# Node stage and message stage of a graph network joined into one program, with h kept on the chip, an index ring of six quads and earlier table fills

### What does this kernel compute?

```python
def reference(x, src, dst, edge_attr_64, edge_weight, kernel, bias, eW1, eb1, eW2, eb2, nW1, nb1, nW2, nb2, gamma, beta):
    # layer 0: weighted sum over the neighbours, a linear layer, relu, residual, norm
    agg = segment_sum(edge_weight[:, None] * x[dst], src, num_segments=N)
    h = layernorm(x + relu(agg @ kernel + bias))
    # layer 1: edge messages, sum by destination, node update
    m = relu(concat([h[src], h[dst], edge_attr], 1) @ eW1 + eb1) @ eW2 + eb2
    s = segment_sum(m, dst, num_segments=N)
    u = relu(concat([h, s], 1) @ nW1 + nb1) @ nW2 + nb2
    return layernorm(h + (layernorm(h + u) * gamma + beta))
```

### What was edited?

The node stage becomes the head of the message program. h stays in the space of `M`, and its transpose takes the place of `aggd`, so hT and h are neither stored nor loaded; the bias eb1 becomes a 97th row of the message matmul, so B is stored without it. A goes ahead of B in the order of products, both through a ring of six tiles, and gathers wait for A alone. Node chunks have 1, 2, 3, 4, 5, 5 and 5 blocks, and ScalarE normalizes them. To find room, the message stage has 22 gather buffers for 24, 8 tiles of destination rows for 16, one copy of `sst` for two, and its squares are formed in `lhs`. In the first program the ring of indices has six quads for three, all three fills are issued at the start, five of the seven early degree blocks move into the loop behind, and ScalarE issues two of the first four window loads.

```diff
-    NGAT = 24
+    NGAT = 22
+    ND_Q = 2
-    FILL = 2
+    FILL = 8
-        HEAD_DB = 7
-        deg_at = {2 + (b - HEAD_DB) * 3 // 2: b for b in range(HEAD_DB, NDB)}
+        HEAD_DB = 2
+        deg_at = {2 + (b - HEAD_DB) * 6 // 5: b for b in range(HEAD_DB, NDB)}
-            r, s, t = k % 2, 4 * (k % 3), ND + 4 * k
+            r, s, t = k % 2, 4 * (k % IQ), ND + 4 * k
...
-            if k >= 3:
+            if k >= IQ:
                 for j in range(4):
-                    dve.wait_ge(q_add[s + j], 16 * (k // 3))
+                    dve.wait_ge(q_add[4 * (k % 3) + j], 16 * ((k - IQ) // 3 + 1))
...
+                        for r in range(TABLES):
+                            fill(r)
                         for b in range(NB):
                             act.wait_ge(s_xmm, b + 1)
...
-                            if b in fill_after:
-                                fill(fill_after[b])
...
                         for i in range(NI):
                             xk_group(i)
-                            for b in range(*((0, 0), (0, 1), (1, 3), (3, 5), (5, HEAD_DB))[i]):
-                                degree(b)
+
+                        for b in range(HEAD_DB):
+                            degree(b)
...
+        for n in (1, 2, 3, 4, 5, 5, 5):
+            parts.append((sum(x for _, x in parts), n))
+        for b in range(NB):
+            ab_ops.append(("A", b))
+            if b % 2 and b >= 3:
+                ab_ops.append(("B", (b - 3) // 2))
+        ab_ops += [("B", b) for b in range((NB - 3) // 2, NB)]
...
+                            for i, (z, b) in enumerate(ab_ops):
+                                c = part_of[b]
+                                if z == "A" and b == parts[c][0] and 1 <= c < NPC - 2:
+                                    chunk(c + 2)
+                                sp.wait_ge(n_ev, i + 1)
+                                sp.dma_start((A_d if z == "A" else B_d)[b * P:(b + 1) * P, :], ring[:, i % NR, :]).then_inc(n_st[i % NR], 16)
+                            for r in range(NR):
+                                sp.wait_ge(n_st[r], stored["B"][r])
...
+                            for r in range(NR):
+                                pool.wait_ge(n_st[r], stored["A"][r])
                         for t in range(n_tiles):
+                            if first_pass and t == NGAT - 4:
+                                pool.wait_ge(n_ab, 2 * NB)
...
+                        def norm(b):
+                            act.activation(h[:, b, :], h[:, b, :], ACT.Identity, bias=shift[:, i, z:z + 1],
+                                           scale=rstd[:, i, z:z + 1]).then_inc(n_h, 1)
+                        def transposed(b):
+                            act.copy(aggd[:, b, :], ps_t[:, b % 2, 0:2 * P]).then_inc(n_tc, 1)
+                        def evacuated(i):
+                            act.copy(ring[:, i % NR, :], ps_p[:, i % 4, :]).then_inc(n_ev, 1)
...
-                            pe.matmul(ps_p[:, t % 4, :], lhs[0:SW + EA, t % (4 * NQ), :], rhs[0:SW + EA, b % 8, :],
+                            pe.matmul(ps_p[:, t % 4, :], lhs[0:SW + EA + 1, t % (4 * NQ), :], rhs[0:SW + EA + 1, b % 8, :],
...
-                                src = (hT if q < 2 else aT)[:, i, q % 2, 0:n * P]
+                                src = aggd[:, u:u + n, q * P:(q + 1) * P] if q < 2 else aT[:, i, q % 2, 0:n * P]
```

More of the change, by code:

```diff
@@ L201, in build @@
         n_w = sem("n_w")
[L202 to L209, removed]
+        wab = sb(ctx, "wab", [P, 4, HID])
+        wa, wb = wab[:, 0:2, :], wab[:, 2:4, :]
+        aggd = sb(ctx, "aggd", [P, NB, D])
+        M = sb(ctx, "M", [P, NB, DM])
+        flat = M.rearrange("p h c -> p (h c)")
+        PARTS = 2 * TABLES * BPI * D
+        sumT = flat[:, 0:4 * NP].rearrange("p (q n) -> p q n", q=4)
+        h = flat[:, 4 * NP:4 * NP + NB * D].rearrange("p (b c) -> p b c", c=D)
         first_layer = ExitStack()
         bias = sb(first_layer, "bias", [P, D])
+        base_i = sb(first_layer, "base_i", [P, NG], I32)
+        base = sb(first_layer, "base", [P, NG])
+        first_b = sb(first_layer, "first_b", [P, n_tiles])
+        src_c = sb(first_layer, "src_c", [P, n_tiles])
         tri = sb(first_layer, "tri", [P, P])
@@ L315, in build @@
         KT = DM // P
-        FW = TR // P // FILL * D
-        fill_after = {1: 0, 3: 1, 12: 2}
+        IQ = 6
+        FP = 104
+        FW = TR // FP // FILL * D
         clear_after = {6: 0, 10: 1, 13: 2, 16: 3, 18: 4, 21: 5}
@@ L428, in _ @@
                             for j in range(4):
+                                if k == 0 and j >= 2:
+                                    continue
                                 g = sum_tiles[sum_of[t + j]][0]
@@ L644, in fill @@
                         def fill(r):
-                            act.dma_start(table[r].rearrange("(p a n) c -> p a (n c)", p=P, a=FILL),
-                                          zeros[:, None, :].broadcast_to([P, FILL, FW])).then_inc(s_tables[r], 16)
+                            act.dma_start(table[r].rearrange("(p a n) c -> p a (n c)", p=FP, a=FILL),
+                                          zeros[0:FP, None, :].broadcast_to([FP, FILL, FW])).then_inc(s_tables[r], 16)
                         def cleared(j):
                             act.copy(M[:, ZV + j, :], M[:, 0, :]).then_inc(s_m, 1)
+                        for r in range(TABLES):
+                            fill(r)
                         for j in (9, 10, 11):
@@ L692, in turned @@
                             act.copy(mt[:, u % 3, 0:n], ps_k[:, u % 2, 0:n]).then_inc(d_mt, 1)
+                        act.wait_ge(m_tab0, 3)
+                        for g in range(NI):
+                            act.wait_ge(s_xst[g], 16)
+                        for j in (2, 3):
+                            g = sum_tiles[sum_of[ND + j]][0]
+                            at = act.snap(act.value_load(mbase_i[0:1, g:g + 1], min_val=0, max_val=NP - W) * D)
+                            act.dma_start(win[j * SW:(j + 1) * SW, 0, :],
+                                          xk_f[bass.ds(at, SW * D)].rearrange("(n c) -> n c", c=D)).then_inc(q_win[0], 16)
                         act.wait_ge(s_const, CONST_STEPS)
@@ L828, in _ @@
                                 pool.wait_ge(s_tables[table_of[i]], 16)
-                            pool.indirect_dma_start(table[table_of[i]][:, :], bass.IndirectOffsetOnAxis(ap=idx[:, s:s + 1], axis=0),
+                            pool.indirect_dma_start(table[table_of[i]][:, :], bass.IndirectOffsetOnAxis(ap=idx[:, i % (4 * IQ):i % (4 * IQ) + 1], axis=0),
                                                     msg[:, s, :], None, compute_op=ALU.add).then_inc(q_add[s], 16)
@@ L1009, in over_windows @@
                     one_pass()
-        dense_sum.close()
         over_windows(neighbour_pass, pass_sems, 0, NWN)
         first_layer.close()
-        n_half = sem("n_half")
-        n_in = sems("n_in", TABLES)
-        n_x = sem("n_x")
+        n_in = sems("n_in", 2)
         n_acc = sem("n_acc")
-        n_sum = sem("n_sum")
+        n_sq = sem("n_sq")
         n_var = sem("n_var")
         n_rs = sem("n_rs")
+        n_nm = sem("n_nm")
         n_h = sem("n_h")
@@ L1212, in build @@
-        aggregate.close()
-        node_weights.close()
-        nw1 = sb(ctx, "nw1", [P, 4, HID])
-        w2 = sb(ctx, "w2", [P, 4, D])
+        n_ev = sem("n_ev")
+        NR = 6
+        n_st = sems("n_st", NR)
+        parts = []
+        for n in (1, 2, 3, 4, 5, 5, 5):
+            parts.append((sum(x for _, x in parts), n))
+        NPC = len(parts)
+        part_of = [c for c, (u, n) in enumerate(parts) for _ in range(n)]
+        ab_ops = []
+        for b in range(NB):
+            ab_ops.append(("A", b))
+            if b % 2 and b >= 3:
+                ab_ops.append(("B", (b - 3) // 2))
@@ new lines, in build @@
+        ab_ops += [("B", b) for b in range((NB - 3) // 2, NB)]
+        assert sorted(ab_ops) == sorted([(z, b) for z in "AB" for b in range(NB)])
+        stored = {z: [max([16 * (i // NR + 1) for i, op in enumerate(ab_ops) if op[0] == z and i % NR == r], default=0)
+                      for r in range(NR)] for z in "AB"}
+        wts = sb(ctx, "wts", [P, 8, HID])
+        nw1 = wts[:, 0:4, :]
+        w2 = wts[:, 4:6, :].rearrange("p a (b n) -> p (a b) n", n=D)
+        nw2 = wts[:, 6:8, :].rearrange("p a (b n) -> p (a b) n", n=D)
@@ L1221, in build, with gat @@
         nb2 = sb(ctx, "nb2", [P, D])
-        sumT = sb(ctx, "sumT", [P, 4, NP])
+        gathers = ExitStack()
+        gatA = sb(gathers, "gatA", [P, NGAT - 4, HID])
+        def gat(t):
+            i = t % NGAT
+            return gatA[:, i, :] if i < NGAT - 4 else wab[:, i - NGAT + 4, :]
         m_tab = sem("m_tab")
@@ L1250, in message_sum @@
                 rhs = sb(st, "rhs_m" + tag, [P, 8, HID])
-                drow = sb(st, "drow_m" + tag, [SW, 4 * NQ, P], I32)
-                sq = sb(st, "sq_m" + tag, [SW, 4, 2 * P])
```

(174 more changed lines are left out.)

233 lines of the change are left out of this document (26 added, 207 removed).

### What did one profiled run look like?

The page is one execution under the profiler, slowest core; times in us unless marked ns, Lnnn a source line. Parts: engine busy times, 40 slices in busy tenths (PEclk is TensorE's granted clock), DMA queues, the critical chain, the costliest instruction groups (busy, mean ns, idle before and its releaser), DMA issues. The chain is left out here.

```text
span 1371.8 us, 21858 instructions
## 1 busy us (share of the span) xinstructions
PE 1143.7 (83%) x4757; PEld 519.1 (38%) x4757; DVE 789.1 (58%) x2211; ACT 662.5 (48%) x1643; POOL 799.2 (58%) x673
## 2 busy tenths in 40 slices
PE   5476677786788829967999999999999899699996
PEld 4343333332566614432222222222233333255654
DVE  8388788989533244616555555555566566233454
ACT  2345455445232203325777776777788688111011
POOL 0178888877777704347777776777766563123222
PEclk9778899879899959998999999999999999899998
DMA  8777788778777757959888888888999885212110
GB/s 339 247 116 117 118 134 122 121 108 115 115 117 113 87 170 272 347 196 308 271 262 255 251 256 268 268 260 254 270 287 267 241 265 174 80 53 78 54 41 33
DMA packets 149673, 255.50 MB, mean 186 GB/s; under 512 B 24396, under 2 KB 85965, under 8 KB 148764
## 3 DMA queue, kind: packets, MB, share of 16 engines
q0 software_dynamic: 62512, 136.01, 43.3%
q1 hardware_dynamic: 86060, 107.63, 26.1%
q10 hardware_dynamic: 960, 10.35, 1.9%
HBM read 190.79 MB, written 63.11 MB: 185 GB/s over the span
## 5 line engine op out<-in xcount | busy, mean ns | idle before, releaser
L1307 POOL DMA_INDIRECT gat_ma<-A_scratch,sci x392 | 375.7, 958 | 162.6 <-issue 97.4
L1425 PE MATMUL ps_p_ma<-rhs_ma,lhs_ma 96*128 96x512 f32 x784 | 404.2, 625 | 42.3 <-DVE gat_ma L1329 22.1
L829 POOL DMA_INDIRECT table_scratch<-msg_q,idx_q x204 | 330.0, 1617 | 100.7 <-issue 55.6
L1390 ACT ACTIVATE gat_ma<-gat_ma 128x512 f32<-128x512 f32 x392 | 242.4, 618 | 141.4 <-DVE gat_ma L1329 141.3
L1329 DVE TENSOR_TENSOR gat_ma<-ps_p_ma,gat_ma 128x512 f32<-128x512 f32 x392 | 258.8, 680 | 3.7 <-PE ps_p_ma L1425 3.4
L1425 PEld LDWEIGHTS ps_p_ma<-rhs_ma,lhs_ma 96*128 96x128 f32 x784 | 121.9, 190 | 279.3 <-issue 187.1
L749 PE MATMUL ps_k_d<-kr_d,lw_d 128*128 128x250 f32 (+3 forms) x376 | 153.4, 525 | 74.8 <-DVE M L607 48.9
L1347 DVE TENSOR_TENSOR sumT<-ps_t_ma,sumT 128x128 f32 x264 | 75.0, 284 | 128.6 <-PE ps_t_ma L1444 121.6
L1376 ACT ACTIVATE sq_ma<-drow_ma,nwin 32x128 f32<-32x128 int32 (+1 forms) x264 | 116.0, 440 | 19.5 <-DMA drow_ma<-in_dst_row 19.5
L749 PEld LDWEIGHTS ps_k_d<-kr_d,lw_d 128*128 128x128 f32 x376 | 72.4, 223 | 130.2 <-issue 72.5
L1436 PE MATMUL ps_a_ma<-gat_ma,hot_ma 128*32 128x512 f32 x784 | 104.8, 607 | 3.2 <-ACT gat_ma L1390 3.2
(11 more groups left out here) (152 smaller groups left out, 1367.2 us busy)
## 6 DMA issues: line engine op xcount, KB each, us to landing
rhs_ma<-B_scratch SPq DMA_DIRECT2D x264, 64.0 KB
srow_q<-in_src_row SPq DMA_DIRECT2D x51, 256.0 KB, 4.1
lhs_ma<-in_eaT SPq DMA_DIRECT2D x98, 128.0 KB
table_scratch<-M ACTq DMA_DIRECT2D x3, 3328.0 KB, 17.2
part<-table_scratch SPq DMA_DIRECT2D x15, 640.0 KB, 6.2
win_q<-xk_scratch SPq DMA_DIRECT2D x204, 32.0 KB
A_scratch<-ao SPq DMA_DIRECT2D x25, 256.0 KB, 3.4
B_scratch<-bo SPq DMA_DIRECT2D x25, 256.0 KB, 2.3
```

Source lines behind the costliest of these rows:

```text
L829: pool.indirect_dma_start(table[table_of[i]][:, :], bass.IndirectOffsetOnAxis(ap=idx[:, s:s + 1], axis=0), msg[:, s, :], None, compute_op= ...
L1307: pool.indirect_dma_start(gat[:, t % NGAT, :], None, A_d[:, :], bass.IndirectOffsetOnAxis(ap=sci[:, t:t + 1], axis=0)).then_inc(m_gat[t % ...
L1390: act.activation(gat[:, t % NGAT, :], gat[:, t % NGAT, :], ACT.Relu).then_inc(m_relu, 1)
L1425: pe.matmul(ps_p[:, t % 4, :], lhs[0:SW + EA, t % (4 * NQ), :], rhs[0:SW + EA, b % 8, :], start=True, stop=True).then_inc(m_prod, 1)
```

### What were the times without the change?

| stretch of the span, us | stage | PE busy | DVE busy | ACT busy | POOL busy | granted clock | GB/s |
|---|---|---|---|---|---|---|---|
| 20 to 100 | start of the first program | 49.25 | 51.52 | 32.88 | 31.95 | 0.74 | 224 |
| 200 to 300 | sums over neighbours | 75.41 | 89.03 | 48.02 | 83.18 | 0.85 | 120 |
| 300 to 400 | sums over neighbours | 79.11 | 65.53 | 40.12 | 76.64 | 0.91 | 114 |
| 540 to 560 | node stage | 18.73 | 11.70 | 7.32 | 8.06 | 1.00 | 325 |
| 600 to 620 | node stage to messages | 7.17 | 5.61 | 3.20 | 9.68 | 0.80 | 210 |
| 700 to 800 | message stage | 97.03 | 57.35 | 71.69 | 70.83 | 1.00 | 254 |
| 1250 to 1300 | node update | 50.00 | 21.29 | 5.50 | 15.42 | 1.00 | 74 |

### What was predicted before the run?

It took the first program's start, GpSimd's scatter chain and TensorE in the node stage as bounds; start 6, scatters 7, node stage 2 and seam 10 sum to 25 us, 1370.94 to about 1346 us, range 1328 to 1362 us.

### Did it help?

Run time went up by 3.9%.

The changed kernel takes 1426.43 us (median; 1422.38 to 1428.76) beside 1371.33 us of the kernel before on the same chip: ratio 1.0394, 95% interval 1.0362 to 1.0425. Its profiled execution has a span of 1426.9 us (1371.8 before).

A forecast was written before the change was run, and what follows sets the result against it.

The forecast's parts named there:

- Node stage: TensorE between scatters and seam: 106.6 us of matmul work remain, dropping hT and h stores shortens little; 2 us off.
- The smaller first chunk: At the start of the node stage: a smaller first chunk of nodes gives perhaps 2 us.
- Start of the first program: Before the first scatter at 61.95 us: moving degree blocks behind frees some, though fills share the DMA; 6 us off.
- Scatters: GpSimd's chain, about 30 us idle between scatters: a longer index ring lets DVE run ahead; 7 us off.
- Seam: TensorE's 17.8 us idle before the first message product: about 8 us should stay, 10 us off.
- Message stage and node update at the same pace: After the seam: TensorE 97% busy in messages and fully busy in the node update, so both keep their pace.
- The way to the other side: Message stage, two quads of destination rows: refills wait 0.4 us for each of 98 quads, 39 us, 1385 us; slower 0.09.

### Why was the prediction wrong?

The forecast was 1346 us (1328 to 1362 us), 25 us faster, as a sum of four gains and two stages that keep their pace. Measured: 1426.43 us, 55 us slower. The main cause is the order of work in two queues of the new node stage, not an amount of work: with both orders mended (DVE gives a chunk's shift, the mean's term of its norm, ahead of the next chunk's sums, and SyncE loads chunks earlier) the kernel takes 1383.08 us, 13.5 us over the kernel before as timed beside it (1369.6 us) in place of 55 us. The second is the shape of the fills, many small packets: with their old shape as well it takes 1370.52 us, no longer different from the kernel before.

- **Node stage, 2 us off; measured +61.7 us. This step failed.** The prediction said that 106.6 us of products and transpositions on TensorE remain, so that the stage keeps its length; idle time inside the stage it put at nothing. The work did remain (100.5 + 11.9 us, where 97.2 + 9.4 us were); the supply did not. In the changed kernel the loads of chunk c+2 stand on SyncE's queue behind the last store of chunk c-1, and DVE sums chunk c+2 before it gives the shift of chunk c+1. TensorE's own order, the first transposition of a chunk ahead of the last products of the chunk before it, closes the loop. So the norms of a chunk wait for the loads of the next one, about 10 us, and its sums, 6 us, while TensorE has only one chunk of products to do. One turn takes 24.67 and then 24.22 us (the loads are issued at 535.16, 559.83 and 584.05 us) for a chunk of three and one of four blocks, where the undisturbed pace of 7.0 us for two blocks gives 10.5 and 14 us. TensorE waited 55.3 us inside the stage, 3.9 us before. It also ran slower, 106.8 us busy in the stage for 96.6 us before: the granted clock averages 0.66 from 520 to 560 us, between its levels of 1.2 and 2.4 GHz (1.00 before), and the first products after a wait take 3.6 us for four where they otherwise take 1.88 us. Of the 55 us lost, 23.4 us stay with SyncE's order alone changed, 15.0 us with DVE's alone, 13.5 us with both. SyncE's order stands in the diff and DVE's in the code of the change, so both were legible beforehand. The kernel before had the next chunk's sums on DVE too, but behind three of a chunk's five norms: DVE waits 5.03 us for loads at 550.77 us there, and TensorE then only 0.67 us.
- **The smaller first chunk, the 2 us themselves: measured 6.1 us off.** From the last scatter to the first transposition it is 22.6 us instead of 28.7 us; no run tells how much of that is the chunk of one block.
- **What was left of the stage** with both orders mended is 24.3 us of waits for ScalarE, 3.9 us before. ScalarE now does the norms that DVE did, in one stream with the copies of transpositions and the evacuations (the copies of products out of PSUM), and TensorE waits 1.17 us about once in two blocks. This share is read from the trace; no run moved the norms.
- **Start of the first program, 6 us off; measured 16.5 us on.** The prediction counted the fills as a share of the DMA. They cost more through the engine that issues them: with pieces of four rows on 104 partitions instead of thirteen rows on 128, the issue of the third fill lasts 19.6 us, ScalarE evacuates x @ K from 28.03 us instead of 15.24 us, and the first scatter begins at 78.44 us. With the old shape, still issued at the start, it begins at 60.10 us, 1.9 us earlier than before: the degree blocks no longer hold TensorE up (3.4 us before), but it waits 8.7 us for the loads of x, which take a median of 21.2 us to land for 8.5 us before: the share of the DMA that the prediction had named. The Trainium skill says in "Perfetto Trace Analysis", section "DMA Instruction — HWDGE (DVE, Sync)", that the profiled slice of such a DMA covers the generation of its descriptors but not the movement of the data, and that the sequencer is free for its next instruction only at the end of the slice. The traces agree: ScalarE's next instruction begins at 24.54 us, at the end of the 22.03 us slice; with large pieces the slices end after 2.51 us while the data takes 25.5 us (median) to land.
- **Scatters, 7 us off; measured 14.7 us off.** The mechanism was right: the waits for messages between scatters fell from 16.0 to 0.6 us, and with the index ring put back to three quads they are 12.9 us. Of the shorter stretch the ring accounts for 6.5 us and the late start for 5.7 us: with the old shape of the fills, scattering from 60.10 us on, the stretch is 407.1 us, where it is 401.4 us with the late start and 416.1 us in the kernel before. The late start uses the gain up: the last scatter ends 1.8 us later than before. Without it, with the fills in their old shape, it ends 10.9 us earlier than before, and 13.5 us with the orders mended too, close to the 13 us that the prediction had put on start and scatters together.
- **Seam, 10 us off; measured 7.8 us off.** Right in mechanism. Of the 17.8 us that TensorE idled ahead of the first message product, 10.0 us stay for the last store of B and the window load behind it; the prediction put that at 8 us.
- **Message stage and node update at the same pace: right within 5 us.** To the first product of the node update it is 4.9 us more. One wait for features, 4.3 us at 1126.94 us, stands some 15 us behind the five one-off loads of biases and norm constants on SyncE's queue. The kernel before has the same loads and waits 1.3 us at that place; why the wait grew isn't shown.
- **The way to the other side** feared 39 us from the ring of two quads of destination rows. It was the wrong place: ScalarE waits for those rows 7.1 us in the message stage, 4.0 us before.

### What carries over to other kernels?

When a stage is rebuilt, busy time on the bound engine says what it could take; whether it gets its data in time is decided by the order in the in-order queues. For each new loop, write down what instruction n of every queue waits for, loads and stores included, and follow one item around: if it meets a load of a later item, that load's latency is paid each time. Here that was about 10 us in every turn of 24 us. A DMA can also be work for the engine that issues it, 22 us here for three fills in 4 KB pieces: keep such transfers off an engine that has compute to do next.

### What had not been expected of the hardware

Of three like fills on one queue, each 3.3 MB in pieces of four rows (4 KB), the issues took 0.84, 1.48 and 19.65 us; with pieces of thirteen rows (13 KB) all three took 0.66 to 0.97 us. The rate was lower too: from 20 to 40 us the core moved 289 GB/s with the small pieces, everything beside them included, and 423 to 427 GB/s with the large ones. The small pieces also stood on 104 partitions instead of 128; which of the two matters, and why only the third issue is held, no run here shows.
